# Moving one operand of VectorE's comparisons and of the attention weighting into PSUM

### What is the reference?

```python
def _L0_gnn_ref(x, edge_index, W0, b0, W1, b1, W2, b2):       # three such sums
    ...
    for W, b in ((W0, b0), (W1, b1), (W2, b2)):
        agg = jax.ops.segment_sum(x[src], dst, num_segments=n)
        neigh = agg * inv[:, None]
        x = jax.nn.relu(jnp.concatenate([x, neigh], axis=-1) @ W + b)
def gat_conv(h, src, dst, W, att_src, att_dst, gat_b, n):      # attention
    ...
    alpha = jnp.exp(alpha - amax[dst])
    denom = jax.ops.segment_sum(alpha, dst, num_segments=n)
    alpha = alpha / denom[dst]
    msg = xh[src] * alpha[:, :, None]
    out = jax.ops.segment_sum(msg, dst, num_segments=n)
def _L2_gnn_ref(h, edge_index, edge_attr, ...):
    ...
    msg = jax.nn.relu(h[src] + edge_attr)
    aggr = jax.ops.segment_sum(msg, dst, num_segments=n)
def _L3_gnn_ref(x, edge_attr, edge_index):
    messages = x[src] + edge_attr
    aggr = jax.ops.segment_sum(messages, dst, num_segments=x.shape[0])
    return x + aggr
```

### Which lines change?

The window of column numbers, which is one operand of every comparison, lies in PSUM (its own bank) instead of SBUF. In `gat_pass` ScalarE writes the exponentials of the attention scores a second time, into a bank of PSUM, and VectorE's weighting of the rows reads them there. To free a bank in `aggregate`, the sums of a half step's two groups of tiles share one bank in place of having one each; TensorE therefore waits for both additions of the half step before, and VectorE's additions wait until both groups are summed.

```diff
--- before.py
+++ after.py
@@ -707,8 +707,8 @@
 
     high = [P, P]
     dense = follow and follow.dense
-    NB = 2 * GPH
-    bank_of = lambda h, q, k: net.psum[0:high[k], (h * SG + q) % NB * 512 + k * W:(h * SG + q) % NB * 512 + (k + 1) * W]
+    bank_of = lambda h, q, k: net.psum[0:high[k], h * 512 + (k * SG + q) * W:h * 512 + (k * SG + q + 1) * W]
+    window = net.psum[:, 2 * 512:2 * 512 + W]
     name = lambda k: [net.sem(f"{tag}_{k}{h}") for h in range(S)]
     index_ready = net.sem(f"{tag}_index")
     onehot_ready = name("onehot")
@@ -760,9 +760,8 @@
                     for h in range(S):
                         pe.wait_ge(piled[h], n + 1)
                         pe.wait_ge(gathered[h], n * 16 * ST + 16 * ST)
+                        pe.wait_ge(added, n * 2 * GPH + h * SG + SG)
                         for q in range(SG):
-
-                            pe.wait_ge(added, n * 2 * GPH + h * SG + q + 1 + 2 * GPH - NB)
                             for k in range(GT):
                                 t = q * GT + k
                                 last = nc.tensor.matmul(bank_of(h, q, 0),
@@ -785,7 +784,7 @@
             nc.vector.memset(A[:, :], 0.0)
             if extra:
                 nc.vector.memset(Cc[:, 0:REG], 1.0)
-            nc.vector.tensor_copy(net.window[:, :], net.window0[:, :])
+            nc.vector.tensor_copy(window, net.window0[:, :])
             nc.vector.tensor_copy(net.base_now[:, 0:NGRP], net.base[:, 0:NGRP]).then_inc(cleared, 1)
             dve.wait_ge(cleared, 1)
             dve.sem_inc(added, 2 * GPH)
@@ -801,7 +800,7 @@
                         onehot[:, h * ST:(h + 1) * ST, :],
                         net.rel_n[:, bass.ds(i * 2 * HALF + h * ST, ST)].unsqueeze(2)
                         .broadcast_to([P, ST, W]),
-                        net.window[:, :].unsqueeze(1).broadcast_to([P, ST, W]),
+                        window.unsqueeze(1).broadcast_to([P, ST, W]),
                         ALU.is_equal).then_inc(onehot_ready[h], 1)
                     if extra == "count":
                         dve.wait_ge(onehot_ready[h], r * NIT + i + 1)
@@ -816,7 +815,7 @@
                     for q in range(SG):
                         at = dve.value_load(net.base_now[0:1, bass.ds(i * 2 * GPH + h * SG + q, 1)],
                                             min_val=0, max_val=N)
-                        dve.wait_ge(summed[h], n * SG + SG + q + 1)
+                        dve.wait_ge(summed[h], n * SG + 2 * SG)
 
                         dve.wait_ge(added, n * 2 * GPH + 2 * GPH + h * SG + q)
                         if extra:
@@ -849,7 +848,7 @@
                 for k in range(ahead):
                     stage_index(net, k, k).then_inc(index_ready, 1)
 
-                nc.vector.tensor_scalar(net.window[:, :], net.window[:, :], float(W), None, ALU.add)
+                nc.vector.tensor_scalar(window, window, float(W), None, ALU.add)
                 nc.vector.tensor_scalar(net.base_now[:, 0:NGRP], net.base_now[:, 0:NGRP], float(W), float(N),
                                         ALU.add, ALU.min).then_inc(cleared, 1)
                 dve.wait_ge(cleared, r + 2)
@@ -871,6 +870,7 @@
     onehot = [net.onehot[:, h, :, :] for h in range(2)]
     staged = [net.wtmp[0:W, h * 512:(h + 1) * 512] for h in range(2)]
     bank = lambda k: net.psum[:, k * 512:(k + 1) * 512]
+    window = bank(4)[:, 0:W]
 
     sem = lambda k: net.sem(f"ep_{k}")
     two = lambda k: [net.sem(f"ep_{k}{h}") for h in range(2)]
@@ -993,7 +993,7 @@
             V.memset(Cc[:, 0:REG], 0.0)
             for h in range(2):
                 V.memset(attr[h], 0.0)
-            V.tensor_copy(net.window[:, :], net.window0[:, :])
+            V.tensor_copy(window, net.window0[:, :])
             V.memset(net.src_n[:, NTILE:], 0.0)
             V.memset(net.rel_n[:, NTILE:], 0.0)
             dve.wait_ge(lists, 48)
@@ -1007,7 +1007,7 @@
                         dve.wait_ge(packed[h], n + 1)
                     V.tensor_tensor(onehot[h], net.rel_n[:, bass.ds(i * 2 * HALF + h * HALF, HALF)].unsqueeze(2)
                                     .broadcast_to([P, HALF, W]),
-                                    net.window[:, :].unsqueeze(1).broadcast_to([P, HALF, W]),
+                                    window.unsqueeze(1).broadcast_to([P, HALF, W]),
                                     ALU.is_equal).then_inc(onehot_ready[h], 1)
 
                 def add(i, n, k, h):
@@ -1047,7 +1047,7 @@
                 n = dve.snap(r * NIT + (NIT - 1))
                 for h in range(2):
                     add(NIT - 1, n, 0, h)
-                V.tensor_scalar(net.window[:, :], net.window[:, :], float(W), None, ALU.add)
+                V.tensor_scalar(window, window, float(W), None, ALU.add)
                 V.tensor_scalar(net.base_now[:, 0:NGRP], net.base_now[:, 0:NGRP], float(W), float(N),
                                 ALU.add, ALU.min).then_inc(cleared, 1)
 
@@ -1345,6 +1345,7 @@
     own3 = own_edge.rearrange("p (t f) -> p t f", f=2 * H)
     chain = [flat[0:H, 2304:2464], net.work[0:H, 4096:4256]]
     bank = lambda k: net.psum[:, k * 512:(k + 1) * 512]
+    factors, window = bank(2)[:, 0:P], bank(3)[:, 0:W4]
     score_t, max_e = bank(0)[:, 0:P], bank(0)[:, P:2 * P]
     heads4 = lambda x: x.rearrange("p (t h) -> p t h", h=H)
 
@@ -1459,6 +1460,7 @@
                     S.activation(alpha, change, ACT.Exp).then_inc(alpha_ready, 1)
                     act.wait_ge(scored, n + 3)
                     S.activation(ring[s][:, :, D:D + H], u4[:, 0], ACT.Exp)
+                    S.activation(factors, u[:, 0:P], ACT.Exp)
                     S.activation(own_p, u[:, P:2 * P], ACT.Exp).then_inc(weighed, 1)
                     if not isinstance(j, int):
                         hold(act.snap(n - 1), 1)
@@ -1583,7 +1585,7 @@
             dve.sem_inc(shifted, 1)
             with dve.Fori(0, R) as r:
                 dve.wait_ge(shifted, r + 1)
-                V.tensor_scalar(net.window[:, 0:W4], net.window0[:, 0:W4], net.offset[:, 0:1], None, ALU.add)
+                V.tensor_scalar(window, net.window0[:, 0:W4], net.offset[:, 0:1], None, ALU.add)
                 V.tensor_scalar(lane, lane0, net.offset[:, 0:1], None, ALU.add)
                 V.tensor_scalar(final, net.offset[0:H, 0:1], 0.0, None, ALU.is_equal)
                 V.tensor_scalar(net.base_now[:, :], net.base[:, :], net.offset[0:1, 0:1], float(N),
@@ -1593,7 +1595,7 @@
                 def compare(j, k):
                     V.tensor_tensor(onehot[k], net.rel_n[:, bass.ds(j * 2 * HALF, 2 * HALF)].unsqueeze(2)
                                     .broadcast_to([P, 2 * HALF, W4]),
-                                    net.window[:, 0:W4].unsqueeze(1).broadcast_to([P, 2 * HALF, W4]),
+                                    window.unsqueeze(1).broadcast_to([P, 2 * HALF, W4]),
                                     ALU.is_equal).then_inc(onehot_ready, 1)
 
                 def add(j, n, h, mark):
@@ -1726,7 +1728,7 @@
                     for h in range(2):
                         x = ring[s][:, h * HALF:(h + 1) * HALF, :]
                         by_head = x[:, :, 0:D].rearrange("p t (h c) -> p t h c", h=H)
-                        V.tensor_tensor(by_head, by_head, x[:, :, D:D + H].unsqueeze(3)
+                        V.tensor_tensor(by_head, by_head, heads4(factors)[:, h * HALF:(h + 1) * HALF].unsqueeze(3)
                                         .broadcast_to([P, HALF, H, C]), ALU.mult).then_inc(message[h], 1)
                     assert mark[0] == STEPS, mark
                     if not first:
```

### What does the profiler show before the change?

The page is one execution under the profiler, slowest core; times in us unless marked ns, Lnnn a source line. Parts: engine busy times, 40 slices in busy tenths (PEclk is TensorE's granted clock), DMA queues, the critical chain, the costliest instruction groups (busy, mean ns, idle before and its releaser), DMA issues. The chain is left out here.

```text
span 15602.4 us, 101802 instructions
## 1 busy us (share of the span) xinstructions
PE 6067.7 (39%) x27042; PEld 4765.5 (31%) x27043; DVE 3418.8 (22%) x6131; ACT 997.2 (6%) x1981; POOL 9507.8 (61%) x9490
## 2 busy tenths in 40 slices
PE   3333333333333444443334333473333436333333
PEld 2333333333332233232233333331222223233233
DVE  4222222000001111112233333342111114111111
ACT  1000000000000000000000000040001102000000
POOL 1666666666666666665556665405766771566666
PEclk8555555555555555555555555576666767555555
DMA  3111111111111222222222222222222322221221
GB/s 92 47 48 47 47 47 45 48 48 49 48 49 47 56 57 58 56 60 53 59 64 63 64 64 62 63 73 90 86 84 87 90 85 84 63 54 53 54 55 52
DMA packets 518282, 956.11 MB, mean 61 GB/s; under 512 B 173581, under 2 KB 327634, under 8 KB 516604
## 3 DMA queue, kind: packets, MB, share of 16 engines
q0 software_dynamic: 301056, 623.59, 15.7%
q1 hardware_dynamic: 217120, 331.46, 6.9%
HBM read 846.72 MB, written 107.67 MB: 61 GB/s over the span
## 5 line engine op out<-in xcount | busy, mean ns | idle before, releaser
L739 POOL DMA_INDIRECT work<-rows_a,index x4704 | 4666.1, 992 | 2325.4 <-issue 1545.5
L768 PE MATMUL psum<-onehot,work 128*128 128x80 f32 x12544 | 2707.5, 411 | 4472.1 <-DMA work<-rows_a,index 3186.0
L768 PEld LDWEIGHTS psum<-onehot,work 128*128 128x128 f32 x12544 | 2618.4, 320 | 4576.7 <-issue 4553.7
L1390 POOL DMA_INDIRECT regionC<-attention_rows,index x1568 | 1611.9, 1028 | 1139.0 <-PE psum L1492 584.1
L903 POOL DMA_INDIRECT work<-rows_b,index x1568 | 1640.9, 1046 | 800.5 <-issue 499.2
L739 POOL DMA_INDIRECT work<-rows_b,index x1568 | 1542.7, 984 | 756.7 <-issue 517.2
L826 DVE TENSOR_TENSOR regionA<-regionA,psum 128x80 f32 x784 | 184.9, 236 | 5287.5 <-remote 3452.8
L975 PE MATMUL psum<-regionB,onehot 128*80 128x256 f32 x3136 | 865.7, 443 | 531.5 <-ACT regionB L952 461.0
L975 PEld LDWEIGHTS psum<-regionB,onehot 128*80 128x80 f32 x3136 | 549.0, 178 | 806.6 <-issue 662.0
L182 POOL COPY work<-regionB 128x500 f32 (+1 forms) x75 | 45.2, 603 | 1050.3 <-DVE regionB L648 1050.3
L800 DVE TENSOR_TENSOR onehot<-rel_n,window 128x1280 f32<-128x1280 f32 x392 | 584.6, 1492 | 181.5 <-issue 180.3
(11 more groups left out here) (338 smaller groups left out, 7248.1 us busy)
## 6 DMA issues: line engine op xcount, KB each, us to landing
regionB<-in_edge_attr SPq DMA_DIRECT2D x195, 512.0 KB
work<-rows_a,index POOLq DMA_INDIRECT x4704
work<-rows_b,index POOLq DMA_INDIRECT x3136
work<-edge_columns SPq DMA_DIRECT2D x98, 512.0 KB
regionC<-attention_rows,index POOLq DMA_INDIRECT x1568
x_transposed<-regionA SPq DMA_DIRECT2D x75, 250.0 KB, 6.6
rows_a<-regionC SPq DMA_DIRECT2D x50, 250.0 KB
h_transposed<-regionB SPq DMA_DIRECT2D x50, 250.0 KB, 5.1
```

The costliest lines, as they stand in the source:

```text
L739: pool.indirect_dma_start(rows3[h][:, t, :], None, table, bass.IndirectOffsetOnAxis(ap=net.index[:, k, h * ST + t:h * ST + t + 1], axis=0) ...
L768: last = nc.tensor.matmul(bank_of(h, q, 0), rows3[h][:, t, :], onehot[:, h * ST + t, :], start=(k == 0), stop=(k == GT - 1))
L1390: pool.indirect_dma_start(ring[s][:, t, :], None, net.XH, bass.IndirectOffsetOnAxis(ap=net.index[:, k, t:t + 1], axis=0)).then_inc(gathere ...
```

### How fast was the old version?

| | before |
|---|---|
| time, median of 3 | 15628.77 us |
| the profiled execution: its own time / span | 15604.61 us / 15602.4 us |
| GpSimd (POOL) busy | 9507.8 us (61%) |
| TensorE (PE) busy | 6067.7 us (39%) |
| VectorE (DVE) busy | 3418.8 us (22%) |
| ScalarE (ACT) busy | 997.2 us (6%) |
| DMA engines, software queue | 15.7% of their span |
| `aggregate`, comparison L800 | x392, 1492 ns each |
| `aggregate`, addition L826, one operand in PSUM | x784, 236 ns each |
| `edge_pass`, comparison L1008 | x99, 1491 ns each |

### What was expected?

The prediction took GpSimd's indirect gathers to set the pace in the six gather passes. Removed blocking of 270 + 85 + 65 = 420 us, 90% kept, gave 380 us off: 15,250 us, 8 times in 10 between 15,150 and 15,400.

### Faster or slower?

The edit hardly moved the run time (+0.37%).

The changed kernel takes 15686.67 us (median of 8 runs, 15661.98 to 15701.82), the kernel before 15626.78 us (8 runs, 15608.83 to 15631.26): a ratio of 1.0037, 95% interval [1.0027, 1.0048]. It is slower by 60 us, where 380 us less were forecast. The profiled execution after took 15657.88 us (span 15655.9 us).

A forecast was written before the change was run, and what follows sets the result against it.

The forecast's parts named there:

- The block and its size: Six gather passes: VectorE reading two SBUF operands shuts GpSimd out of SBUF; one gather lost 0.98 us, 420 us in all.
- 270 + 85 + 65 = 420 us: Removable gather time over 0.944 us each: 270 us in aggregate, 85 in attention, 65 in the edge pass.
- The price of a comparison: VectorE's comparisons: an operand in PSUM costs no more per element, so VectorE's time stays the same.
- GpSimd is the pacemaker in aggregate, so most of it arrives: GpSimd sets the pace in aggregate, so most removed blocking becomes gain; in attention and the edge pass it waits for others.
- 90% of all 420 us kept: Whole kernel: 90% of the 420 us of removed blocking was taken as gain, 380 us.
- The price of an earlier GpSimd: Costs set against the gain: 49 more ScalarE exponentials, at most 15 us, mostly hidden, and later additions off GpSimd's path.
- The way to the other side: Block depends on any VectorE SBUF use; coarser waits cost 0.4 us in 196 steps: 15,710 us; slower had chance 0.04.

### Why was the prediction wrong?

The prediction took 380 us off, to 15,250 us; measured are 60 us more. The main cause: in the attention pass GpSimd, no longer held by VectorE, had begun seven or eight gathers of a step instead of six when TensorE ran the small matmuls on which the rest of the step hangs. The result of these matmuls then came 29.6 us after them on average in place of 0.2 us, and the pass grew from 2659.5 to 2775.2 us.

**The block and its size: right.** The prediction read from one gather of 1.93 us that VectorE's comparison of two SBUF operands shuts GpSimd out, and that an operand in PSUM ends that. After the change, gathers inside a comparison take 0.94 us; the mean gather in `aggregate` fell from 992 and 984 ns to 949 and 947. Forecast were 270 + 85 + 65 = 420 us of blocked time removed; measured are 262 + 100 + 71 = 433 us. (The 7840 gathers that the prediction counts should be 9408, six passes of 1568; the sum didn't use that number.) The Trainium skill, in SBUF — State Buffer, section "SBUF: two separate sides", says that a VectorE operation with two SBUF inputs holds the port pair that it shares with GpSimd, against a GpSimd operation that reads SBUF, for the whole instruction. Each of these gathers reads its row numbers from SBUF. The trace agrees, with 288 us of excess over 0.944 us a gather in the `aggregate` gathers before and 26 us after.

**The price of a comparison: right.** 1485 ns with the window in PSUM, 1492 ns before.

**"GpSimd is the pacemaker in aggregate, so most of it arrives", and 90% of all 420 us kept: wrong, and this is the step that failed.** GpSimd is the busiest engine, but it doesn't run freely: at the steps' boundaries it waits for TensorE's sums (in the edge pass for VectorE's addition). The prediction said itself that GpSimd waits for others in the attention and the edge pass, and still counted the 150 us of blocking there as gain at 90%. Making GpSimd faster lengthened its waits: 433 us of blocking went, and 477 us of idle time in front of the gathers came. In `aggregate` 262 us of blocking became a gain of 118 us by the traces; with that part of the change alone the kernel took 0.9904 of the time before, 150 us less. In the attention pass 100 us of blocking became a loss of 116 us, in the edge pass 71 us a loss of 55.

**The price of an earlier GpSimd: put at nothing, and the main cause of the outcome.** Against the gain the prediction set only 49 more exponentials on ScalarE, at most 15 us, and later additions off GpSimd's path. The attention pass went from 2659.5 to 2775.2 us. It has a chain: TensorE's small "chain" matmuls bring the tiles' score maxima together, a VectorE scan needs them, and most of the step's work needs the scan. Before, VectorE's weighting (the multiplication of each gathered row by its factor) and comparison held GpSimd early in the step, six gathers had begun when the chain matmuls ran, and their semaphore came 0.2 us after. After, seven or eight had begun, and it came 29.6 us after on average, near the end of the 32 gathers: the scan waited 1305.9 us in 43 steps for that update, against 24.6 us in 38 before, and the work behind it moved out from under the gathers. That this is the cause and not a companion is shown by holding GpSimd back in the changed kernel, with the operands left in PSUM and the second exponential in place. With gathers 4 to 32 of a step waiting for the chain matmuls, the pass took 2555.3 us and the kernel 0.9869 of the time before, 1.7% less than without that wait. With the second gather held by 3.6 us, the late scans were gone (31.5 us in 45 steps), the pass took 2718.5 us and the kernel 0.9998. An operand in PSUM shows no cost of its own: in the kernel before, with all operands in SBUF and the same wait for the chain matmuls, the pass took 2563.1 us, against 2555.3 us in PSUM. No run has the second exponential alone, so a small cost of its own, hidden under the wait, can't be excluded.

**The sum.** With the attention pass alone put back the kernel took 0.9953 of the time before, with the edge pass put back too 0.9904. The change is thus three parts: `aggregate` -0.96% (-150 us), edge +0.49% (+77 us), attention +0.84% (+131 us), each within some 30 us. All the attention loss goes with the weighting's operand, which holds or frees the first gather of a step: with that alone put back to SBUF, and the exponential that fed its PSUM copy taken out, the pass took 2669.2 us. For the edge pass the traces show the same sign (GpSimd's wait for VectorE's addition of the edge features rose from 217.9 to 349.6 us, VectorE's comparison's wait for a late semaphore update from 728.0 to 1135.0), but no run isolated its cause; that it is the same one is argued and not shown.

**The way to the other side that the prediction named was not it.** It was that the block depends on any use of SBUF, and that the shared banks' coarser waits cost 0.4 us a step. The block went, and the part with the coarser waits is the one part that gained; whether they took a share of its gain, no run tells. The true danger, a faster GpSimd that catches TensorE behind its stream, stood in no sentence, though the trace before had signs of it: after a later group of the attention step's matmuls ScalarE's copy of their sums waited 1566.1 us in 43 steps for an update that the trace can't put down to any instruction's end ("remote"), while TensorE was recorded as idle. In the changed kernel that copy waited 945.5 us in 49 steps, which suggests that part of the lateness only moved forward, from this copy to the scan.

### What carries over to other kernels?

An engine that is busiest in the profile isn't the pacemaker if it waits for others at each step: ask what ends its idle time, and what its pauses give to the others, before a block is counted as a gain. When GpSimd issues indirect gathers in long streams, put the short, dependent TensorE work of a step before the stream of gathers, with a wait on GpSimd if need be; here one wait of 325 us in total shortened the pass by 220 us. Read "remote" waits (the trace names no instruction whose end gave the update) as possible late results of an engine that looks idle, and test them by holding the stream back.

### What did the hardware show that I had not expected?

- TensorE's results come late around GpSimd's streams of indirect gathers. In the attention pass the semaphore of the chain matmuls came 0.2 to 0.6 us after them on average in the kernels where at most six gathers of a step had usually begun, and 9.7 and 29.6 us after in those with seven or eight, at nearly the same time since the first. In the `aggregate` pass that reads `rows_b` the last semaphore of a group of matmuls came over 1 us late in 61% of cases before the change and 64% after; the mean over all groups was 8.7 and 11.0 us. There, when GpSimd had to wait for it, it stood still for 5.0 us (median of 60 waits before) or 6.1 us (64 after): the update comes some time after the last gather is issued. Whether the issuing or the transfers that follow it hold TensorE up, no run here shows.
- In and just after such streams many records of TensorE come at distances that are multiples of 0.70 us. In the attention pass after the change the starts of consecutive matmuls are 0.6 to 6 us apart 419 times; 45% of these distances lie within 0.015 us of one, where chance would give 4%; before it was 7% of 141. For SyncE, over the whole kernel, it is 26% of 788 after and 37% of 763 before. The timeline of the kernel after, TensorE's matmuls of L1534, just after GpSimd's last gather of the step (8601.58 to 8602.52 us):

```profile
8602.60 0.18 PE L1534 MATMUL psum<-turn,work 128*128 128x16 f32 x1 [1.83 <-issue]
8604.70 0.18 PE L1534 MATMUL psum<-turn,work 128*128 128x16 f32 x1 [1.92 <-issue]
8606.10 0.18 PE L1534 MATMUL psum<-turn,work 128*128 128x16 f32 x1 [1.22 <-issue]
...
8606.80 0.18 PE L1534 MATMUL psum<-turn,work 128*128 128x16 f32 x1 [0.52 <-issue]
```

  The steps are 2.10, 1.40 and 0.70 us. What TensorE waits for in that time (instructions, data, the semaphore's way) no run here shows. The profiled execution, at 15657.88 us, wasn't slower than the others, which speaks against lateness made by profiling.
- The page of the Trainium skill already named (SBUF — State Buffer, "SBUF: two separate sides") says that DMA and compute can't slow each other at SBUF's ports. The runs here don't contradict the rule for ports, since they don't tell by which way TensorE is slowed; but they show that TensorE's results come later when more gathers are out, by 29.6 us on average at one semaphore.
- A wait can make a kernel faster: three lines on GpSimd, which hold gathers 4 to 32 of an attention step until the chain matmuls are done, took 0.74% off the kernel before and, on top of the change, 1.7%.
